# Softmax sum and reciprocal two taps sooner, and a binary convolution on four 64x64 tiles of TensorE, in a deformable-attention kernel on one core

**Profiler page.** One profiled execution on the slowest core, in us unless ns is written; L12 is line 12 of the kernel. 1 busy time (PEld: TensorE's weight loads), 2 busy tenths in 40 slices (PEclk: granted clock), 3 DMA queues, 4 the chain that ended last, 5 costly groups with the idle time before them and its releaser, 6 DMA issues.

```text
span 99.2 us, 1591 instructions
## 1 busy us (share of the span) xinstructions
PE 80.8 (81%) x598; PEld 32.7 (33%) x598; DVE 69.6 (70%) x89; ACT 45.8 (46%) x73; POOL 55.6 (56%) x42
## 2 busy tenths in 40 slices
PE   5999798698999785979979799979999999950000
PEld 4554281112344232324233345424242234420000
DVE  1405869989989930997994984998876434548990
ACT  3101999947999920099815590050000064003960
POOL 7950000189950899999999985984949000000600
PEclk9999999999999999999999999999999999999555
DMA  2997000000000000000000000000000000000055
GB/s 52 224 363 275 1 0 0 0 7 0 0 0 0 0 7 0 0 0 0 7 0 0 0 7 0 0 3 0 0 7 0 0 0 7 0 0 3 0 217 206
DMA packets 2169, 3.43 MB, mean 35 GB/s; under 512 B 368, under 2 KB 880, under 8 KB 2160
## 3 DMA queue, kind: packets, MB, share of 16 engines
q1 hardware_dynamic: 1872, 2.89, 8.5%
q10 hardware_dynamic: 288, 0.43, 1.8%
HBM read 2.27 MB, written 1.05 MB: 33 GB/s over the span
## 4 chain that ended last, share of the span: by engine, by line
PE 44%; issue 15%; ACT 13%; POOL 12%; DVE 12%; ACTq 1%; DVEq 0%; POOLq 0%
PE banks L420 14%; PE banks L440 11%; PE banks L469 8%; POOL ap L738 7%; DVE prod L837 5%; POOL sum L746 5%; ACT tab L599 4%; ACT hat L604 3%; PE banks L487 3%; DVE banks L813 2%; ACT prod L717 2%; PE banks L393 2%; PE banks L433 2%; PE banks L385 2%; ACT prod L719 1%
## 5 line engine op out<-in xcount | busy, mean ns | idle before, releaser
L837 DVE TENSOR_TENSOR prod<-banks,vpad 128x1024 f32<-128x1024 f32 (+1 forms) x33 | 38.5, 1186 | 11.2 <-PE banks L420 11.1
L738 POOL TENSOR_TENSOR ap<-ays,hat 128x512 f32<-128x512 f32 x23 | 28.9, 1290 | 13.7 <-ACT ays L611 13.7
L420 PE MATMUL banks<-ap,cst 64*64 64x512 f32 x184 | 26.0, 599 | 3.6 <-POOL ap L738 1.8
L746 POOL TENSOR_TENSOR sum<-prod 128x1024 f32<-128x1024 f32 x8 | 19.0, 2376 | 4.6 <-DVE prod L837 4.6
L440 PE MATMUL banks<-prod,wo 64*64 64x512 f32 x128 | 17.7, 591 | 0.0
L420 PEld LDWEIGHTS banks<-ap,cst 64*64 64x64 f32 x184 | 7.5, 132 | 16.4 <-issue 9.1
L611 ACT ACTIVATE ays<-banks 128x512 f32<-128x512 f32 x8 | 4.7, 592 | 15.0 <-DVE a L822 15.0
L420 PE MATMUL banks<-a,cst 64*64 64x512 f32 x72 | 10.2, 602 | 1.1 <-DVE prod L837 0.6
L770 POOL TENSOR_SCALAR prod<-prod,prm,st 128x512 f32<-128x512 f32 x2 | 1.5, 776 | 15.1 <-ACT st L711 15.1
L599 ACT ACTIVATE tab<-u,cst 128x1024 f32<-128x1024 f32 x8 | 8.9, 1141 | 0.2
L440 PE MATMUL banks<-sum,wo 64*64 64x512 f32 x64 | 9.0, 589 | 0.0
(11 more groups left out here) (80 smaller groups left out, 83.1 us busy)
## 6 DMA issues: line engine op xcount, KB each, us to landing
out_dram<-prod SPq DMA_DIRECT2D x4, 256.0 KB, 2.1
xs<-x_dram SPq DMA_DIRECT2D x3, 256.0 KB, 5.1
wcf<-w_conv_dram SPq DMA_DIRECT2D x1, 288.0 KB, 5.4
wab<-w_abs_dram SPq DMA_DIRECT2D x1, 288.0 KB, 5.1
xs<-x_dram ACTq DMA_DIRECT2D x1, 256.0 KB, 4.0
cst<-const_dram SPq DMA_DIRECT2D x1, 227.0 KB, 5.3
win<-w_in_dram ACTq DMA_DIRECT2D x1, 160.0 KB, 2.6
cst<-const_dram SPq DMA_DIRECT2D x1, 128.0 KB, 5.7
```

The costliest lines, as they stand in the source:

```text
L420: mm = pe.matmul(ps_w[t % 2][rows_out, g, :], sel_of(g)[rows_in, rows_out], weights_at(t)[rows_in], start=True, stop=True)
L738: pool.tensor_tensor(ap[:, j % RAP, :], ays[:, t // TAPS % RY, :], hat[:, yh, 0, kx, :], ALU.mult).then_inc(s_ap, 1)
L746: pool.tensor_tensor(sum2[:, n % NS], prod[:, t % PR], prod[:, (t + 1) % PR], ALU.add).then_inc(s_s2, 1)
L837: nc.vector.tensor_tensor(by_half_row(prod[:, t % PR, g, :]), by_half_row(ps_w[t % 2][:, g, :]), v_window(g, yh, ky, kx), ALU.mult).then_i ...
```

**Starting point.**

- median of 3 runs: 101.33 us (101.04 to 101.79)
- the profiled execution's own time: 101.12 us
- its span, first to last instruction: 99.2 us
- PE busy: 80.8 us (81%)
- DVE busy: 69.6 us (70%)
- POOL busy: 55.6 us (56%)
- ACT busy: 45.8 us (46%)
- mean granted TensorE clock: 0.96

**Task.**

```
v    = q @ W_value + b_value                       # q is x as 1024 tokens of 64 channels
off  = q @ W_off + b_off                           # 8 heads x 4 points x (x, y)
attn = softmax(q @ W_attn + b_attn) over 4 points
out  = sum over points of attn * bilinear sample of v at (pixel + off)
x1   = out @ W_out + b_out + q
```

```
y = conv3x3(sign(x1 + move0), mean|w| * sign(w))
y = (y - mean(y)) * gamma / sqrt(var(y) + 1e-5) + beta
y = y + x1 + move1
out = where(y >= 0, y, a * y) + move2
```

**Patch.** Three things are changed.

1. On DVE, `softmax_sum(1)` stands after `product(3)` and not after `product(5)`, and `softmax_recip(1)` after `product(4)` and not after `product(6)`.
2. The convolution is done on four 64x64 tiles of the array: for each kernel position and half, four matmuls (two images of each of two pairs), each with 64 input and 64 output channels. The weights are no longer block-diagonal (one ACT sign of 128x576 in place of two of 64x576, and one POOL memset less). Both pairs of a half are done together, so that PE's order is by kernel row, then pair.
3. Through `quadrant` the second pair's images come out of the convolution swapped. So its x1 is stored swapped: in the upper half ACT writes `x1n` from PSUM and then copies its two 64x512 parts crosswise to `x1`; in the lower half ACT (not DVE) writes the two parts from PSUM crosswise. The second pair is taken first in the last steps, and is stored by two 64x512 transfers, so SP issues 6 and not 4.

```diff
-        wcb = sb("wcb", [P, K * K, P], BF16)
+        wcb = sb("wcb", [P, K * K, C], BF16)
...
             for n in range(G * YH):
-                yh, g = divmod(n, G)
+                yh, g = final_chunk(n)
                 sp.wait_ge(s_res, n + 1)
-                sp.dma_start(chunk_of(out, g, yh), chunk(res, g, yh)).then_inc(s_done, 16)
+                if g == 0:
+                    sp.dma_start(chunk_of(out, g, yh), chunk(res, g, yh)).then_inc(s_done, 16)
+                else:
+                    for i in range(PAIR):
+                        rows_in, rows_out = quadrant(i, g)
+                        sp.dma_start(chunk_of(out, g, yh)[rows_in], chunk(res, g, yh)[rows_out]).then_inc(s_done, 16)
...
-            def convolve_row(yh, g, ky, first_row, last_row):
+            def convolve_row(yh, ky, first_row, last_row):
                 for kx in range(K):
                     y0 = yh * RH + first_row + ky
-                    mm = pe.matmul(ps_y[yh][g][:, first_row * W:last_row * W], wcb[:, ky * K + kx, :],
-                                   sg[:, g, y0:y0 + last_row - first_row, kx:kx + W], start=(ky == 0 and kx == 0),
-                                   stop=(ky == K - 1 and kx == K - 1 and last_row == RH), skip_group_check=True)
+                    for g in range(G):
+                        for i in range(PAIR):
+                            rows_in, rows_out = quadrant(i, g)
+                            mm = pe.matmul(ps_y[yh][g][rows_out, first_row * W:last_row * W], wcb[rows_in, ky * K + kx, :],
+                                           sg[rows_in, g, y0:y0 + last_row - first_row, kx:kx + W], start=(ky == 0 and kx == 0),
+                                           stop=(ky == K - 1 and kx == K - 1 and last_row == RH), skip_group_check=True)
...
+            def convolve_rest():
+                convolve_row(0, 2, RH - 1, RH).then_inc(s_y, 1)
                 for ky in range(K):
-                    mm = convolve_row(1, g, ky, 0, RH)
+                    mm = convolve_row(1, ky, 0, RH)
                 mm.then_inc(s_y, 1)
...
-            for g in range(G):
-                pe.wait_ge(s_sg, 3 + g)
-                convolve_rest(g)
+            pe.wait_ge(s_sg, 4)
+            convolve_rest()
...
+            act.wait_ge(s_acc, UPPER_UNITS)
+            nc.scalar.activation(x1n[:], ps_out[1][:], ACT.Identity, bias=prm[:, p_bo:p_bo + 1]).then_inc(s_x1, 1)
+            nc.scalar.activation(chunk(x1, 0, 0), ps_out[0][:], ACT.Identity, bias=prm[:, p_bo:p_bo + 1]).then_inc(s_x1, 1)
...
+            for i in range(PAIR):
+                rows_in, rows_out = quadrant(i, 1)
+                nc.scalar.activation(chunk(x1, 1, 0)[rows_out], x1n[rows_in], ACT.Identity).then_inc(s_x1swap, 1)
             copy_ay(6)
...
-            for i in range(PAIR):
-                at = slice(i * C, (i + 1) * C)
-                nc.scalar.activation(wcb[at, :, at], wcf[at, :].rearrange("p (k c) -> p k c", k=K * K), ACT.Sign).then_inc(s_wc, 1)
+            nc.scalar.activation(wcb[:], wcf[:].rearrange("p (k c) -> p k c", k=K * K), ACT.Sign).then_inc(s_wc, 1)
...
                 sign(g, 1, ps_out[g][:], st[:, 16:17], s_sg)
+            for i in range(PAIR):
+                rows_in, rows_out = quadrant(i, 1)
+                nc.scalar.activation(chunk(x1, 1, 1)[rows_out], ps_out[1][rows_in], ACT.Identity,
+                                     bias=prm[rows_in, p_bo:p_bo + 1]).then_inc(s_x1swap, 1)
...
+                if t == 3:
+                    softmax_sum(1)
+                if t == 4:
+                    softmax_recip(1)
                 if t in ROW_AFTER:
                     n = ROW_AFTER.index(t) + 1
                     attend(n)
                     weight(TAPS * n)
-                if t == 5:
-                    softmax_sum(1)
-                if t == 6:
-                    softmax_recip(1)
...
             for n in range(G * YH):
-                g, yh = divmod(n, YH)
-                dve.wait_ge(s_y, n + 1)
+                yh, g = divmod(n, G)
+                dve.wait_ge(s_y, yh + 1)
                 nc.vector.bn_stats(bns[:, n, :], ps_y[yh][g][:]).then_inc(s_bns, 1)
```

More of the change, by code:

```diff
@@ L251, in deformable_attention_then_binary_conv @@
         s_gs = sem("g_signs_ready")
+        s_gn = sem("g_x1_placed")
         def chunk(t, g, yh):
@@ L343, in units_done, with final_chunk @@
             return at + 1 + (g if at == len(UNITS) - 1 else 0)
+        def final_chunk(n):
+            yh, k = divmod(n, G)
+            return yh, G - 1 - k
         def quadrant(i, g):
@@ L533, in _ @@
             pe.wait_ge(s_f1, 1)
-            pe.wait_ge(s_wc, 2)
+            pe.wait_ge(s_wc, 1)
             pe.wait_ge(s_sg, 2)
-            pe.wait_ge(s_zero, 4)
-            convolve_above(0, 0)
+            pe.wait_ge(s_zero, 3)
+            convolve_above(0)
             project(UNITS[-1])
-            for g in range(G):
-                for ky in range(K):
-                    if (g, ky) != (0, 0):
-                        convolve_above(g, ky)
+            for ky in range(1, K):
+                convolve_above(ky)
             pe.wait_ge(s_flag, 1)
@@ L546, in _ @@
             with pe.If(beyond > 0):
-                pe.wait_ge(s_x1low, 2)
+                pe.wait_ge(s_x1low, 1)
+                pe.wait_ge(s_x1swap, 4)
                 for n in range(2 * NCH):
@@ L568, in _ @@
                 pe.wait_ge(s_gs, 4)
-                for g in range(G):
-                    for ky in range(K):
-                        convolve_above(g, ky)
+                for ky in range(K):
+                    convolve_above(ky)
             pe.end_ifs()
             pe.wait_ge(s_p, products_done(NT * YH - 1, G - 1))
-            for g in range(G):
-                pe.wait_ge(s_sg, 3 + g)
-                convolve_rest(g)
+            pe.wait_ge(s_sg, 4)
+            convolve_rest()
             pe.wait_ge(s_mv, 1)
@@ L661, in _ @@
             nc.scalar.activation(st[:, 16:17], prm[:, p_bo:p_bo + 1], ACT.Identity, bias=prm[:, p_move0:p_move0 + 1]).then_inc(s_mo, 1)
[L662 to L665 removed]
+            act.wait_ge(s_acc, UPPER_UNITS)
+            nc.scalar.activation(x1n[:], ps_out[1][:], ACT.Identity, bias=prm[:, p_bo:p_bo + 1]).then_inc(s_x1, 1)
+            nc.scalar.activation(chunk(x1, 0, 0), ps_out[0][:], ACT.Identity, bias=prm[:, p_bo:p_bo + 1]).then_inc(s_x1, 1)
+            act.wait_ge(s_zero, 3)
             def sign(g, yh, of, bias, done):
                 nc.scalar.activation(sg[:, g, 1 + yh * RH:1 + (yh + 1) * RH, 1:1 + W], rows(of), ACT.Sign, bias=bias).then_inc(done, 1)
[L670 to L672 removed]
+            act.wait_ge(s_x1, 2)
+            sign(1, 0, x1n[:], prm[:, p_move0:p_move0 + 1], s_sg)
+            sign(0, 0, chunk(x1, 0, 0), prm[:, p_move0:p_move0 + 1], s_sg)
+            for i in range(PAIR):
+                rows_in, rows_out = quadrant(i, 1)
+                nc.scalar.activation(chunk(x1, 1, 0)[rows_out], x1n[rows_in], ACT.Identity).then_inc(s_x1swap, 1)
             copy_ay(6)
             act.wait_ge(s_late, 48)
[L676 to L678 removed]
+            nc.scalar.activation(wcb[:], wcf[:].rearrange("p (k c) -> p k c", k=K * K), ACT.Sign).then_inc(s_wc, 1)
             nc.scalar.activation(wabs[:], wab[:], ACT.Abs, accum_out=st[:, 0:1]).then_inc(s_wab, 1)
@@ L877, in _ @@
             nc.vector.tensor_scalar(flagi[:], flag[:, 0:1], 0.0, None, ALU.is_gt).then_inc(s_flag, 1)
-            for g in range(G):
-                dve.wait_ge(s_sg, G + g + 1)
-                nc.vector.tensor_scalar(chunk(x1, g, 1), ps_out[g][:], prm[:, p_bo:p_bo + 1], None, ALU.add).then_inc(s_x1low, 1)
+            dve.wait_ge(s_sg, G + 1)
+            nc.vector.tensor_scalar(chunk(x1, 0, 1), ps_out[0][:], prm[:, p_bo:p_bo + 1], None, ALU.add).then_inc(s_x1low, 1)
             dve.wait_ge(s_flag, 1)
@@ L932, in _ @@
                         residual_of(yh, g, ps_gout[yh][g], s_gx)
+                dve.wait_ge(s_gx, 4)
+                dve.wait_ge(s_x1low, 1)
+                dve.wait_ge(s_x1swap, 4)
+                nc.vector.tensor_copy(x1[:, 0, :], gacc[:, 0, :]).then_inc(s_gn, 1)
+                for i in range(PAIR):
+                    rows_in, rows_out = quadrant(i, 1)
+                    nc.vector.tensor_copy(x1[rows_out, 1, :], gacc[rows_in, 1, :]).then_inc(s_gn, 1)
+                dve.wait_ge(s_gn, 3)
             dve.end_ifs()
             for n in range(G * YH):
-                g, yh = divmod(n, YH)
-                dve.wait_ge(s_y, n + 1)
+                yh, g = divmod(n, G)
+                dve.wait_ge(s_y, yh + 1)
                 nc.vector.bn_stats(bns[:, n, :], ps_y[yh][g][:]).then_inc(s_bns, 1)
```

32 lines of the change are left out of this document (13 added, 19 removed).

**After the run.** Faster: a run takes 4.0% less time than it did.

The changed kernel takes 97.21 us (median of 4 runs, 97.16 to 97.47) against 101.19 us; the ratio is 0.960 (95% interval 0.956 to 0.965), 4.0 us faster. The forecast was 95.6 us with a range of 94.8 to 98.4: right in direction and range, 1.6 us too fast. Two disturbed executions are left out of the ratios, one of 207.0 us of the first kernel with the exchange in the load of x, and one of 103.14 us of the kernel before.

The account below looks back on a forecast made before the run. PE was taken to bound the kernel, busy 80.8 of 99.2 us. 101.12 - 2.6 (softmax sum and reciprocal sooner) - 3.1 (convolution) = 95.4, with the median 0.2 above: 95.6 us; range 94.8 to 98.4.

Parts of the forecast that it names:

- Part A: In the loop, DVE's softmax sum and reciprocal come sooner, ending POOL's 4.0 us wait and PE's waits for POOL; -2.6 us.
- the late spread of tap 6 with seven units of 0.86: In PE's loop, tap 6's spread starts at 27.65; after seven spreads or projections of 0.86 us, tap 9's starts at 33.7.
- Two units and the turn later, at 33.7 + 2 x 0.86 + 0.5 = 35.9: In PE's loop, two spreads or projections and the probabilities' turn follow tap 9's spread start; tap 10's spread starts at 35.9.
- My bounds of 1.3 and 4.0: Limits on the gain from the earlier softmax sum and reciprocal: 1.3 us from PE's idle times, 4.0 from POOL's wait.
- Part B: Convolution on four 64x64 tiles at once, 0.213 us a round: 3.75 us sooner, +0.65 for a second statistic; -3.1 us.
- the unhidden loads: Rival in the convolution: weight loads are not hidden, a round takes 0.39 us, time 98.4; chance 0.04.
- a limit on results: Rival in the convolution: results leave no faster than in f32, a round takes 0.427 us, time 99.1; chance 0.08.
- tiles in turn: Rival in the convolution: bf16 tiles run one after another, a round costs 0.853 us, time 106.5; chance 0.05.
- The signs' wait: Before the convolution's last rounds PE waits for ACT's lower-half signs, until 81.2; signs' start to last statistic's end, 5.2 us.
- DVE's branch: Near the end, the flag branch may hold DVE after its x1 by at most 1.2 us; statistics end at 85.2 anyway.
- Nothing. If not hidden, 0.3: At the end, six stores with issues of 0.34 us each add nothing; if not hidden, they add 0.3 us.
- a weak part A: Rival in the loop: late products or another wait replace POOL's; gain 0 to 1.3 us, time 97 to 98.2; chance 0.12.

Follow-up runs that it names:

- The shorter carry: Changed kernel with the carry of x for the second pair's upper half done for 64 of 512 columns; one run at 97.58 us, not compared.
- the moved softmax alone: Kernel before with only the softmax sum and reciprocal two taps sooner; 99.17 us, ratio 0.979 to the kernel before.
- the kernel with the memset: Changed kernel with POOL's memset of a 128x1152 bf16 tile that nothing reads put back; 97.28 us, ratio 0.961 to the kernel before.

**Why the prediction was right in kind and 1.6 us off in size.**

**Part A was right as a mechanism.** POOL's wait of 4.0 us went, PE's two waits for POOL went, and the rest of the loop moved up as one, with its half microsecond a row between PE and DVE unchanged. Only the size was off, 2.6 for 2.1. The count from the late spread of tap 6 with seven units of 0.86 came out: the spread of tap 9 started at 34.20, which less the late start of 0.44 is 33.76, for 33.7. The step that failed is the next, "Two units and the turn later, at 33.7 + 2 x 0.86 + 0.5 = 35.9": from the spread of tap 9 to that of tap 10 it was 36.86 - 34.20 = 2.66 us and not 2.2. I took each row of eight as 0.86 of the whole array. The carry of x uses only the two tiles on the diagonal, with four records each: 4 x 0.427 = 1.71 us. From 26.71 those two are held until 28.42, while the spread of tap 6 waits for its product until 28.14, so the diagonal runs 0.28 behind. This stays hidden until the turn, which needs the whole array. The shorter carry showed it in one profiled execution: 9.87, where the changed kernel and the moved softmax alone have 10.15 and the kernel with the memset 10.14. The other 0.2 are the change of tile shape ahead of the turn (0.11 by the earlier trace rows, 36.88 after 35.91 + 0.86) and a turn of 0.59, which I had at 0.5. My bounds of 1.3 and 4.0 held.

**Part B was right, and its rivals fell by the first look.** A round takes 0.213, so neither the unhidden loads (0.39), nor a limit on results (0.427), nor tiles in turn (0.853) is true. The weight loads took 102 to 110 ns for 64 columns of bf16, no less than the 95 to 99 for 128, so "should be shorter for 64" was wrong; four at a time they were hidden all the same. This is the line's view in the changed kernel:

```profile
L485 PEld LDWEIGHTS banks<-sg,wcb x84: 102/107/110, 76.0 to 81.3; 64*64 64x64 bf16 x84
```

The last part took 2.3 us from its start to the end of the last matmul (79.63 to 81.93) against 2.4 forecast without the load ahead. The signs' wait was where I put it: from their start to the end of the last statistic it was 83.25 - 78.22 = 5.0 us, for 5.2. DVE's branch did not count: its first statistics started 0.38 us after its x1, released by PE.

**The stores were costed at nothing, and that was the wrong step.** "Nothing. If not hidden, 0.3": I took the duration of a 128-row issue for one of 64 rows, and asked only whether SP had time. Both were wrong, and "the extra stores end last", which stands in the prediction among the signs of being wrong, is what happened. Any issue in or just behind a series of 64-row ones took 0.47 to 0.60, and above all the data moved at half the rate, at the one place in the program where nothing runs beside them. It cost 1.2 us (a ratio of 0.960 against 0.948 with whole stores, and 3.65 against 2.4 us behind the last tile). My first explanation for it, the backlog of 0.7 us on SP, fell too: with that gone the time stayed. Whole stores gave the time back and cutting by columns gave two thirds of it back, while cutting by rows from two queues gave none.

**The pause of 0.3 us** in DVE's small steps had no place in the forecast at all. I counted the instructions that the change adds to a branch that is never taken as free.

**That the time fell inside the range was in part luck.** The range reached up to 98.4 for a weak part A and for loads that are not hidden. What filled it were the stores and the pause, which had no case in it.

**What to carry to other kernels.**

Cost a transfer by how many partitions it touches as well as by its bytes, and look first at transfers that end the program: here a 64-row half moved at half the rate of a 128-row tile, and nothing hides it there. A fixed exchange of halves can often be moved to where a transfer has slack, here the load. Count work on a tiled array tile by tile: a unit of eight records that uses two of four tiles holds these two twice as long (1.71 us and not 0.86), and the debt is paid at the next instruction that needs all.

**What the runs showed of the hardware that I had not expected.**

- 64-row stores moved 137 to 287 GB/s and 128-row stores 331 to 453; with one of six stores issued on a second queue, that one landed after 3.1 us and the 128-row ones after 3.0 in place of 2.5, with no gain in all.
- An issue by SP took 0.33 to 0.35 us among 128-row stores and 0.58 for a 128-row store between 64-row ones, and 0.45 beside stores of 128x256. Why the neighbour matters stays open.
- DVE's cast of 128x32 took 1.12 or 2.08 us with the length of POOL's memset beside it: it ended 0.04 us behind the memset, at 4.29 or 5.25. In the two kernels with the exchange in the load it started at other times, 3.03 and 3.54, and again ended with a memset, after 0.26 and 1.71 us.
- Rows of eight matmuls lasted 1.28 us and not 1.04 while two of the four tiles ran behind, and 1.07 with the shorter carry. The length of a row is a sign of the debt.
- A pause of 0.31 us (0.03 without) stood between two steps of DVE or not, in nine profiled kernels against four, with the length of a branch that no run takes.
